# A two-layer block (linear attention, then two passes of chosen experts): another order of the attention stage, second-pass W1 copied by VectorE, TensorE reading its expert numbers before it spins

## The edit

STARTS gets other numbers, so another order on every engine. In attention, the gating of the running sum is made before the division (sg * wkv, by GpSimd, for all four chunks), and the product with the reciprocal after it. For chunks 0 to 2 ScalarE scales the output product and VectorE adds x in one operation; the last chunk's output, sum, transposes and copies are handed on in halves or tiles. The counts of tokens are read before the last chunk's places; eight of nine fills of the first list are split between two DMA queues. The buffers of W1 become 23; VectorE copies ten before the first pass, and all 23 of the second pass between the two passes; the DMA copies go. TensorE reads the expert numbers of the second pass before its spin, which shrinks from 28 to 20 matmuls.

```diff
@@ STARTS (excerpt)
-    recip={0: 21.61, 1: 30.51, 2: 39.86, 3: 51.70},
-    wkv_sum={0: 26.62, 1: 35.52, 2: 45.09, 3: 57.83},
-    quotient_d={3: 58.72},
-    gated_d={3: 59.61},
-    residual={0: 37.46, 1: 45.98, 2: 56.74, 3: 66.63},
+    recip={0: 20.19, 1: 31.54, 2: 40.27, 3: 53.17},
+    wkv_sum={0: 23.55, 1: 28.68, 2: 39.51, 3: 49.18},
+    gated_d={3: 56.59},
+    residual={0: 34.90, 1: 47.65, 2: 52.49, 3: 61.84},
...
-    place={0: 55.04, 1: 63.94, 2: 71.06, 3: 77.14},
+    tallies={3: 71.36},
+    place={0: 51.21, 1: 60.48, 2: 66.31, 3: 72.51},
...
-    rstd_o={0: 35.01, 1: 43.66, 2: 52.76, 3: 65.07},
-    rstd_x1={0: 40.72, 1: 49.50, 2: 59.72, 3: 70.26},
-    scatter_0={0: 62.51, 1: 66.42, 2: 72.89, 3: 78.01},
-    scatter_1={0: 63.79, 1: 67.70, 2: 74.17, 3: 79.29},
-    scatter_2={0: 68.98, 1: 71.61, 2: 75.45, 3: 80.57},
-    scatter_3={0: 76.73, 1: 81.85, 2: 83.13, 3: 84.41},
+    gate_kv={0: 24.43, 1: 32.90, 2: 41.78, 3: 53.23},
+    rstd_o={0: 31.45, 1: 40.33, 2: 49.06, 3: 60.27},
+    rstd_x1={0: 37.71, 1: 50.51, 2: 58.69, 3: 66.80},
+    scatter_0={0: 57.42, 1: 61.72, 2: 70.79, 3: 77.14},
+    scatter_1={0: 54.88, 1: 65.53, 2: 69.52, 3: 74.60},
+    scatter_2={0: 51.96, 1: 62.99, 2: 72.06, 3: 73.33},
+    scatter_3={0: 56.15, 1: 64.26, 2: 68.25, 3: 75.87},
@@ GpSimd
-            def quotient(q):
+            def gate_kv(q):
                 pool.wait_ge(s_wkv, q + 1)
-                pool.wait_ge(s_rec, q + 1)
-                g.tensor_tensor(yq[:, c], wkv[:, c], rec[:, c], ALU.mult).then_inc(s_yq, 1)
+                pool.wait_ge(s_sg, q + 1)
...
+                g.tensor_tensor(gkv[:, c], sg[:, c], wkv[:, c], ALU.mult).then_inc(s_gkv, 1)
 
             def gated(q):
-                pool.wait_ge(s_yq, q + 1)
-                pool.wait_ge(s_sg, q + 1)
+                pool.wait_ge(s_gkv, q + 1)
+                pool.wait_ge(s_rec, q + 1)
...
-                g.tensor_tensor(rw[:, c], sg[:, c], yq[:, c], ALU.mult).then_inc(s_rw, 1)
+                g.tensor_tensor(rw[:, c], gkv[:, c], rec[:, c], ALU.mult).then_inc(s_rw, 1)
@@ ScalarE
+            def scaled_o(q):
+                act.wait_ge(s_rs[1], q + 1)
+                for i in range(TPC):
+                    n = q * TPC + i
+                    ins = a.activation(xn[:, n, :], o_tile(q, i), ACT.Copy, scale=rs[:, 1, n:n + 1])
+                ins.then_inc(s_so, 1)
@@ TensorE
-            keep_clock_up(28)
             pe.wait_ge(s_eid, 2)
             second_expert = expert_of(1)
+            keep_clock_up(20)
@@ VectorE
             def residual(q):
-                dve.wait_ge(s_rs[1], q + 1)
-                for i in range(TPC):
-                    n = q * TPC + i
-                    v_ = v.scalar_tensor_tensor(rows1[:, n, 0:C], psO[q % 2][:, i * P:(i + 1) * P], rs[:, 1, n:n + 1],
-                                                xin[:, n, :], ALU.mult, ALU.add)
-                v_.then_inc(s_x1, 1)
+                if q < NQ - 1:
+                    t = tiles_of(q)
+                    dve.wait_ge(s_so, q + 1)
+                    v.tensor_tensor(rows1[:, t, 0:C], xn[:, t, :], xin[:, t, :], ALU.add).then_inc(s_x1, TPC)
+                else:
...
-            tile_pipeline([(-0.72, lambda s: stage_w1(s, first_expert[s])), (-0.74, norm_rows), (4.33, write_row)])
-
+            first_expert = expert_of(0)
+            for s in range(STAGED_EARLY):
+                stage_w1(s, first_expert[s])
...
+            tile_pipeline([(-0.74, norm_rows), (-0.72, stage_rest), (4.33, write_row)])
+
+
+            second_expert = expert_of(1)
+            for s in range(SLOT_TILES):
+                stage_w1(SLOT_TILES + s, second_expert[s])
@@ SyncE
-            for s in range(STAGED):
-                stage_w1(s, expert[s])
-            for s in range(SLOT_TILES + ROWS_AHEAD):
-                if s < SLOT_TILES:
-                    load_row(1, s, tile[s], rows3[:, s, :], s_in3)
-                if ROWS_AHEAD <= s < SLOT_TILES - STAGED + ROWS_AHEAD:
-                    stage_w1(s - ROWS_AHEAD + STAGED, expert[s - ROWS_AHEAD + STAGED])
+            for s in range(SLOT_TILES):
+                load_row(1, s, tile[s], rows3[:, s, :], s_in3)
```

More of the change, by code:

```diff
@@ L71 @@
-    scatter_3={0: 76.73, 1: 81.85, 2: 83.13, 3: 84.41},
[L73 to L90, removed]
+    stats_x={0: 4.20, 1: 5.51, 2: 8.67, 3: 9.98},
@@ new lines @@
+    shift_x={0: 7.09, 1: 8.55, 2: 12.17, 3: 13.14},
+    params={0: 12.29},
+    mix_x={0: 11.47, 1: 17.49, 2: 24.31, 3: 30.32},
+    clamp_k={0: 14.98, 1: 25.67, 2: 31.02, 3: 44.69},
+    kv_product={0: 16.83, 1: 25.01, 2: 35.58, 3: 43.83},
+    scan_k={0: 15.56, 1: 27.41, 2: 36.24, 3: 49.94},
+    scan_kv={0: 18.97, 1: 26.19, 2: 37.51, 3: 45.61},
+    wk_sum={0: 18.19, 1: 29.44, 2: 38.73, 3: 51.71},
+    recip={0: 20.19, 1: 31.54, 2: 40.27, 3: 53.17},
+    wkv_sum={0: 23.55, 1: 28.68, 2: 39.51, 3: 49.18},
@@ new lines @@
+    gated_d={3: 56.59},
+    residual={0: 34.90, 1: 47.65, 2: 52.49, 3: 61.84},
+    scale_logits={0: 43.63, 1: 57.29, 2: 62.96, 3: 68.65},
+    add_gate_bias={0: 44.49, 1: 57.55, 2: 63.22, 3: 68.91},
+    sort_logits={0: 45.21, 1: 57.81, 2: 63.48, 3: 69.17},
+    sort_experts={0: 46.97, 1: 58.27, 2: 64.08, 3: 69.77},
+    gate_shift={0: 46.83, 1: 58.95, 2: 63.94, 3: 69.63},
+    onehots={0: 48.33, 1: 59.09, 2: 64.82, 3: 70.51},
+    gates={0: 48.58, 1: 60.98, 2: 66.81, 3: 70.76},
+    tallies={3: 71.36},
@@ new lines @@
+    transpose_xn={0: 10.05, 1: 16.05, 2: 20.25, 3: 26.98},
+    project_k={0: 12.29, 1: 18.40, 2: 25.13, 3: 33.57},
+    project_v={0: 14.20, 1: 20.75, 2: 29.81, 3: 39.64},
+    project_r={0: 16.55, 1: 22.66, 2: 31.72, 3: 43.09},
+    output={0: 27.91, 1: 36.79, 2: 45.52, 3: 57.41},
+    transpose_x1={0: 38.69, 1: 48.45, 2: 55.10, 3: 62.70},
+    gate={0: 41.49, 1: 53.50, 2: 61.10, 3: 66.93},
+    places={0: 49.40, 1: 59.46, 2: 65.19, 3: 71.29},
+    norm_x={0: 7.33, 1: 11.35, 2: 17.35, 3: 19.95},
@@ L91 @@
+    scale_prev={0: 10.67, 1: 16.67, 2: 21.95, 3: 27.60},
+    exp_k={0: 14.26, 1: 22.63, 2: 28.88, 3: 35.54},
+    tanh_r={0: 19.35, 1: 28.28, 2: 34.47, 3: 45.06},
+    sigmoid={0: 23.23, 1: 31.33, 2: 40.81, 3: 52.08},
+    squares_o={0: 29.93, 1: 38.81, 2: 47.54, 3: 58.48},
+    scaled_o={0: 33.02, 1: 45.66, 2: 50.63},
+    copy_x1={0: 40.21, 1: 52.78, 2: 56.17, 3: 63.97},
+    squares_x1={0: 36.14, 1: 48.94, 2: 53.38, 3: 62.52},
+    gate_exp={0: 47.11, 1: 60.15, 2: 64.69, 3: 69.89},
 )
@@ L112, in build_program @@
     ROW2 = 2 * C + ROW1
-    STAGED = 6
-    ROWS_AHEAD = 5
+    STAGED_EARLY = 10
     FILL = 1 << 20
@@ L193, in build_program @@
         rs = sb("rs", [P, 3, NT])
-        xn = sb("xn", [P, NT, C])
+        xn = over("rows3", NT, C)
         xprev = over("rows3", B, T + 1)
         xm = over("rows3", 3, CHUNK)
-        exp_k = sb("exp_k", [P, 2, CHUNK])
+        exp_k = over("rows2", 2, CHUNK)
         ke = over("rows2", 2, CHUNK)
@@ L206, in build_program @@
         rec = over("rows2", 2, CHUNK)
-        yq = sb("yq", [P, 2, CHUNK])
+        gkv = over("rows2", 2, CHUNK)
         rw = sb("rw", [P, 2, CHUNK])
@@ L246, in build_program @@
         s_w1d = sem("w1_staged")
-        s_w1s = [sem(f"w1_staged{i}") for i in range(STAGED)]
         LOADS = 8
@@ L295, in build_program @@
         s_sg = sem("sigmoid")
-        s_yq = sem("quotient")
+        s_gkv = sem("gated_kv")
+        s_so = sem("o_scaled")
         s_rw = sem("rwkv")
@@ L350, in build_program @@
         psO = [bank[5], bank[1]]
+        psO_late = [bank[1][:, 0:2 * P], bank[0][:, 0:2 * P]]
+        psX1_late = [bank[6][:, 0:2 * P], bank[3][:, 0:2 * P]]
         psX1 = bank[6][:, 0:CHUNK]
@@ L357, in build_program @@
         psE = [bank[5], bank[6]]
+        filler = (fill[:, 2 * C:], fill[:])
+        sorted_rows = (sorted1, sorted2)
         block = ctx.enter_context(nc.Block())
@@ L372, in tile_pipeline, with values @@
                 do(s)
+        def values(engine, ap, high):
+            return nc.values_load_multi_w_load_instructions(
+                ap, engines=[engine], min_val=0, max_val=high,
+                skip_runtime_bounds_check_because="counts of tokens and of tiles, cut off on the chip")[1]
         def tiles_of(q):
@@ L410, in _, with fill_tails @@
             sp.wait_ge(s_fill, 2)
-            filler = (fill[:, 2 * C:], fill[:])
-            sorted_rows = (sorted1, sorted2)
             for r in range(2):
                 sp.dma_start(sorted_rows[r][NO_TILE * P:, :], filler[r]).then_inc(s_filled[r], 16)
[L416 to L433, removed]
+            def fill_tails(r, some):
+                n = values(mybir.EngineType.SP, count_i[0:1, r, some], TOKENS)
+                for e in range(E)[some]:
+                    sp.dma_start(sorted_rows[r][bass.ds(n[e - some.start] + e * BIN, P), :], filler[r]).then_inc(s_filled[r], 16)
             def load_row(r, s, tile, dst, s_in):
@@ L443, in _ @@
             sp.wait_ge(s_cn, 1)
-            fill_tails(0)
+            fill_tails(0, slice(0, E // 2))
```

(131 more changed lines are left out.)

91 lines of the change are left out of this document (33 added, 58 removed).

## What the kernel has to compute

```python
# x: (2, 1024, 128); E = 8 experts, H = 256, top 2 of 8
x = x + _layernorm(_L0_attn_ref(_layernorm(x), ...))
x = x + _layernorm(_L0_ffn_ref(_layernorm(x), ...))

# attention: two decayed running sums over time
xm = x * time_mix + xs * (1.0 - time_mix)          # xs: x one step earlier
k, v, r = xm @ Wk.T, xm @ Wv.T, xm @ Wr.T
k = exp(minimum(k, 60.0)); kv = k * v
wkv = causal_conv(kv, w); wk = causal_conv(k, w) + 1e-09
out = (sigmoid(r) * (wkv / wk)) @ Wo.T
# experts
topk_vals, topk_idx = top_k(softmax(x @ gate_W + gate_b), 2)
boost = x
for i in range(2):
    eo = relu(boost @ W1[e_i] + b1[e_i]) @ W2[e_i] + b2[e_i]
    outs.append(eo); boost = boost + 0.5 * eo
out = layer_norm(x + sum(topk_vals[i] * outs[i])) * gamma + beta
```

## The kernel as it stood

| | before |
|---|---|
| time, median of 3 (lowest to highest) | 187.09 us (186.62 to 187.15) |
| the profiled execution's own time | 186.2 us |
| its span in the profile | 184.4 us |
| busy: TensorE matmul, VectorE, ScalarE, GpSimd | 120.3, 126.0, 89.7, 100.5 us |
| scatter of the 16 tiles, GpSimd L553 | 15.8 us, 988 ns each |
| scatter of the 23 first-pass tiles, GpSimd L564 | 22.5 us, 980 ns each |
| VectorE busy, 138 to 150 us of the span | 11.92 of 12.00 us |
| VectorE busy, 150 to 178 us of the span | 24.80 of 28.00 us |
| granted TensorE clock, 40 to 78 us, and over the span | 0.62 and 0.836 |

### Its profile

One profiled execution on the slowest core, in us unless ns is written; L12 is line 12 of the kernel. 1 busy time (PEld: TensorE's weight loads), 2 busy tenths in 40 slices (PEclk: granted clock), 3 DMA queues, 4 the chain that ended last, 5 costly groups with the idle time before them and its releaser, 6 DMA issues.

```text
span 184.4 us, 3245 instructions
## 1 busy us (share of the span) xinstructions
PE 120.3 (65%) x690; PEld 88.3 (48%) x692; DVE 126.0 (68%) x531; ACT 89.7 (49%) x325; POOL 100.5 (54%) x122
## 2 busy tenths in 40 slices
PE   0233962927863647464299999999599999995000
PEld 0211521607343536321288888874378677773000
DVE  1652699999999834860458999740059999999800
ACT  2149570464451604300146666640168989897500
POOL 8436006294760488786016777774001878888870
PEclk9999995695589555559759999999999999999655
DMA  4992000001200105151346995333857899742000
GB/s 124 250 328 71 0 0 2 0 9 50 59 0 4 57 30 162 47 181 59 79 123 163 321 353 188 128 120 109 259 139 225 213 291 242 212 80 43 16 15 0
DMA packets 23970, 21.90 MB, mean 119 GB/s; under 512 B 4503, under 2 KB 22257, under 8 KB 23952
## 3 DMA queue, kind: packets, MB, share of 16 engines
q1 hardware_dynamic: 19280, 16.18, 30.0%
q0 software_dynamic: 3952, 5.39, 10.2%
q10 hardware_dynamic: 720, 0.13, 0.4%
HBM read 9.78 MB, written 10.72 MB: 111 GB/s over the span
## 4 chain that ended last, share of the span: by engine, by line
DVE 38%; issue 23%; POOL 12%; PE 9%; DMA 7%; ACT 6%; SPq 1%; POOLq 1%; DVEq 0%; ACTq 0%
POOL sorted L564 6%; POOL sorted L553 4%; DVE rows L970 4%; ACT xn L603 3%; PE bank L838 3%; DVE rows L1153 3%; DVE sum_k L948 3%; DMA xin<-in_L_attn_x 3%; DVE rows L1139 2%; DVE mv L1148 2%; DMA sorted<-rows 2%; DMA rows<-sorted 2%; DVE rows L1175 2%; PE bank L851 2%; DVE rows L1163 2%
## 5 line engine op out<-in xcount | busy, mean ns | idle before, releaser
L687 ACT ACTIVATE hT<-bank,w1s 128x128 f32<-128x128 f32 x92 | 28.5, 360 | 7.7 <-PE bank L838 7.7
L564 POOL DMA_INDIRECT sorted<-rows x23 | 22.5, 980 | 17.5 <-DVE rows L1115 10.6
L838 PE MATMUL bank<-xT,w1s 128*128 128x128 f32 x184 | 31.8, 298 | 0.2 <-ACT xT L680 0.2
L851 PE MATMUL bank<-w_all,hT 128*128 x184 | 30.3, 288 | 1.6 <-ACT hT L687 1.4
L838 PEld LDWEIGHTS bank<-xT,w1s 128*128 128x128 f32 x184 | 26.5, 206 | 1.9 <-ACT xT L680 0.4
L680 ACT ACTIVATE xT<-bank 128x128 f32<-128x128 f32 x46 | 12.5, 275 | 29.1 <-PE bank L826 29.1
L851 PEld LDWEIGHTS bank<-w_all,hT 128*128 128x128 f32 x184 | 25.0, 197 | 3.3 <-issue 2.7
L573 POOL DMA_INDIRECT o<-rows x12 | 12.3, 1023 | 18.6 <-DVE rows L1175 15.1
L826 PE MATMUL bank<-ident,rows 128*128 128x128 f32 x46 | 14.5, 319 | 8.7 <-DVE rows L1108 5.9
L577 POOL DMA_INDIRECT o<-rows x11 | 17.9, 1625 | 3.4 <-issue 3.1
L553 POOL DMA_INDIRECT sorted<-rows x16 | 15.8, 988 | 5.9 <-issue 4.0
(11 more groups left out here) (142 smaller groups left out, 268.8 us busy)
## 6 DMA issues: line engine op xcount, KB each, us to landing
rows<-sorted SPq DMA_DIRECT2D x23, 196.0 KB, 3.5
w1s<-w_all SPq DMA_DIRECT2D x23, 129.0 KB, 3.3
sorted<-fill SPq DMA_DIRECT2D x9, 196.0 KB
rows<-sorted SPq DMA_DIRECT2D x23, 68.0 KB, 2.0
xin<-in_L_attn_x SPq DMA_DIRECT2D x4, 256.0 KB, 3.9
w_all<-in_L_ffn_W SPq DMA_DIRECT2D x1, 1024.0 KB, 7.6
o<-rows SPq DMA_DIRECT2D x4, 256.0 KB
sorted<-rows POOLq DMA_INDIRECT x39
```

The costliest lines, as they stand in the source:

```text
L564: g.indirect_dma_start(sorted2, bass.IndirectOffsetOnAxis(ap=rows2[:, s, at:at + 1].bitcast(I32), axis=0), rows2[:, s, :], None, bounds_ch ...
L687: ins = a.activation(hT[:, n % 3, j * P:(j + 1) * P], psH[n % 2][:, j * P:(j + 1) * P], ACT.Relu, bias=w1s[:, n % STAGED, H + j:H + j + 1])
L838: ins = t.matmul(psH[n % 2][:, j * P:(j + 1) * P], w1s[:, n % STAGED, j * P:(j + 1) * P], xT[:, n % 2], start=True, stop=True)
L851: t.matmul(psE[n % 2][:, 0:C], hT[:, n % 3, j * P:(j + 1) * P], w2f[:, bass.ds(e * (HC * C) + j * C, C)], start=(j == 0), stop=False)
```

## On the chip

Faster: a run takes 4.1% less time than it did.

| | before | after |
|---|---|---|
| time, median (lowest to highest) | 187.12 us (186.62 to 190.53, 4 runs) | 179.31 us (178.95 to 179.46, 4 runs) |
| ratio after to before, 95% interval | | 0.9588 (0.9563 to 0.9614) |
| the profiled execution, its span | 186.2, 184.4 us | 179.36, 177.6 us |
| granted TensorE clock over the span | 0.836 | 0.817 |

Disturbed executions, some per cent longer at a lower granted clock, are left out of every ratio; the 190.53 us above is one, and the profile of the run with only the order of the start changed is of another, so of it only rows up to the last scatter into the first list are read.

A forecast was written before the change was run, and what follows sets the result against it. The last chunk's chain was taken to bound the time until the first list is complete, VectorE the second pass. 187.1 - 7.5 (first list) - 1.4 (second pass's start) = 178.2 us; predicted 178.3 us, range 175.6 to 182.5.

The forecast's parts named there:

- the first list: End of attention: the list the first pass reads was to be complete about 7.5 us earlier.
- The chain of the last chunk: Last chunk, reciprocal through gating, output and norms to the scatters: shortens by an estimated 5 us, overlaps allowed.
- the sum and the first product going ahead of the reciprocal or to GpSimd: Last chunk's gating: moving this work was to cut the 3.95 us between the reciprocal's end and the gating product.
- a norm no longer held by a scatter: GpSimd, last chunk's first norm: it started some 2 us after its squares; scatters now stand behind it.
- hand-over in halves: Last chunk: output, sum and copies handed on in halves were to give about 1 us.
- Scatters left behind the last norm: GpSimd, end of the first list: eight scatters left after the last norm instead of ten, 2.5 us less.
- The first pass only shifts: First pass of experts: paced at 1.31 us a tile by TensorE and GpSimd, it should only shift.
- TensorE's reads ahead of the spin: Start of the second pass: reading expert numbers earlier removes TensorE's 1.45 us stand after its spin; gain 1.4 us.
- VectorE's copies just fit: Between the passes: 23 W1 copies with reads, some 6 to 8 us, fit VectorE's idle stretch of 10.34 us.

## Looking back

### Why the prediction was right, and where its steps were wrong

The prediction was 178.3 us (175.6 to 182.5), faster; measured were 179.31 us. That it came so close is partly luck, as two steps erred in opposite ways: 7.5 us were forecast for the first list and 9.1 came; 1.4 were to be gained at the start of the second pass and 2.6 were lost. In spans the forecast was 8.9 us and the result 6.8 (184.4 to 177.6), in medians 7.8.

- **Main cause.** The list that the first pass of experts reads is complete 9.1 us earlier: its last scatter starts at 76.78 instead of 85.92 us. About 4.9 us of that is the order of the first 20 us: ScalarE scales the first chunk at 10.39 instead of 15.53 us, ahead of the second chunk's norm, and VectorE, nearly full from 20 us on in both kernels, gets its first mix at 11.99 instead of 16.23 us. With that order alone put into the kernel before, the last scatter started 4.88 us earlier and the ratio was 0.9692 (0.9603 to 0.9780), where the whole change has 0.9588. With only scatters moved forward in the kernel before, the last one started 2.29 us earlier. The other 2 us of the 9.1 no run separates.
- **The chain of the last chunk, 5 us.** The size was right (its last norm on GpSimd 5.53 us earlier), the reason was wrong. It was put down to the sum and the first product going ahead of the reciprocal or to GpSimd, to a norm no longer held by a scatter, and to hand-over in halves. The gap between reciprocal and gating product did close, from 3.95 to 0.09 us, but the work in it only moved ahead of the reciprocal, which started 1.14 us earlier (52.20 against 53.34): VectorE does 46.85 us of work up to the last gated product before and 46.56 after. The start set it; the first slices of the page before, with VectorE far from full, already pointed there. The later items add some 0.5 us. Of these the first norm came 1.7 us sooner after the gated product (4.14 us instead of 5.87), but 1.2 were lost again before the last norm (6.64 us instead of 5.45): its squares were done at 63.90, and two scatters held GpSimd until 66.10. The new form of gating matters another way: with it undone in the changed kernel, the ratio was 0.9738 instead of 0.9588, while the kernel before with only its start reordered reaches the same gated product at 55.76 us in the old form.
- **Scatters left behind the last norm, 2.5 us.** Mis-sized. The prediction counted ten before and eight after and took 84.66 us for the last start; there were eleven and eight, and the last started at 85.92. The part measured 3.6 us. Moving scatters alone in the kernel before left nine and gave 2.5 us (ratio 0.9868, 0.9794 to 0.9942).
- **The first pass only shifts.** It does: 9.10 us at its first row, 9.46 at its last scatter.
- **TensorE's reads ahead of the spin, a gain of 1.4 us.** This step failed: the second pass gave 2.6 us back. The 1.45 us seen before were the tail of a read of 5.49 us, which began at 126.4 while queued spin matmuls ran until 130.4. Put ahead of the spin it is covered by nothing (113.6 to 119.1), TensorE stands 5.30 us, and the spin then takes 5.86 us, to 125.35, at a granted clock of 0.68 over 114.5 to 125.2 (between the levels of 1.2 and 2.4 GHz), where 28 matmuls without that pause took 6.22, at 1.00. The rows were loaded from 118.80 on. With the spin put back first, the second pass started at 122.14 instead of 125.19 us and the ratio fell from 0.9588 to 0.9492. With the passes' changes alone on the old attention, the kernel was slower, 1.0162 (1.0096 to 1.0228).

  The Trainium skill, "Runtime: NRT & Kernel Launch", section "Instruction fetch mechanics", puts a register load at about 200 ns per register even in bulk; 5.46 us for 23 numbers is 0.24 us each, which is near that, while the first pass's read of as many took 2.43 us, half of it.
- **VectorE's copies just fit.** They do, but with its reads they take 9.6 us (4.82 and 4.78), not the 6 to 8 forecast for both. In the changed kernel 3.92 us were to spare, as TensorE was late; with the spin put back first, 0.74. What the prediction did not see is what they are worth: SyncE no longer reads expert numbers and issues copies. With W1 on DMA again in the changed kernel (and the spin first), the first row of the second pass was loaded at 121.75 instead of 118.40 us, and the ratio was 0.9643 against 0.9492 with VectorE's copies. Part of SyncE's lateness may come from another change: it reads the first pass's tile numbers one by one, and its 23 row loads took 20.0 us, 13.2 before. Whether the copies would pay without that, no run shows.

### What to carry to other kernels

Where an engine is full to the end of a stage, look for the gain at the stage's start: sum its busy time up to a common point in both kernels before crediting any reordering behind it. An idle stretch labelled "issue" after queued work can be the tail of a much longer instruction under it; look up that instruction's own duration before moving it out of its cover. And when a chain gets shorter by 9 us, ask which queue had less to spare than that: SyncE, with W1 on DMA, was ready 2.6 us ahead of the old list and late for the new one.

### What the runs showed of the hardware that was not expected

- One register load of 23 numbers took 2.4 to 2.6 us on TensorE ahead of the first pass and 5.46 to 5.49 ahead of the second, in the kernels before and after alike (6.40 with W1 on DMA again in the changed kernel); on VectorE in the changed kernel 2.42 and 5.20 us; on SyncE in the kernel before 2.13 and 7.64 us. What makes the second so much longer isn't settled.
- With the quotient first in the changed kernel, a scan of 128x512 on VectorE took 2.21 us beside a GpSimd product of two SBUF operands, which took 2.06, while each takes 1.2 to 1.3 us alone. In the kernel before a scan started first (29.20 us) and kept its 1.28 us, and the product beside it took 2.18. The reciprocal beside such a product (53.41 to 54.70 us in the changed kernel) stayed at 3.35 us, as without it. The Trainium skill, "SBUF — State Buffer", section "Who interferes with whom", says that a VectorE instruction with two SBUF inputs contends with a GpSimd instruction that reads SBUF, and one with at most one SBUF input, outside the two-port modes, doesn't; the traces agree.
